# Latent products of an attention layer in two chunks, with the high halves of the probabilities first on ScalarE

### What is the reference?

```
xn = _layernorm(x)
q = _rms_norm(xn @ wq_a.T, q_norm_w) @ wq_b.T        # 32 heads of 128 + 64
kv_c, k_pe = split(xn @ wkv_a.T)                     # 64 + 64
k_nope, v = split(_rms_norm(kv_c, kv_norm_w) @ wkv_b.T)
scores = (q_nope . k_nope + rope(q_pe) . rope(k_pe)) / sqrt(192), causal
s = (softmax(scores) @ v) @ wo.T
g = _silu(_L0_ffn_ref(xn, ...))                      # base + top-2 of 8 low-rank experts
return x + s * g
```

### Which lines change?

The latent products of a block, one call at step 2 of the next block, become two: the first two query tiles of the unit at step 1, the other two at step 4. Each waits only for the transposes that it reads. The buffers of the transposes are freed by half blocks, the copies of the latent result go from step 3 to step 5, and the fillers are spread over other steps: only one output product of an iteration stays behind its last steps, where there were two, and seven instead of six run after the last step. In each step ScalarE makes the high half of the probabilities before, not after, the high halves of fillers and of the latent result; rope weights are still made ahead of it.

```
-    if s % 16 == 12 and pair + 2 < NP:
+    if s % 16 == 8 and pair + 2 < NP:
         out.append(("A", pair + 2))
...
-FFN_STEPS = [8, 9, 12, 13, 14, 16, 17, 20]
-OUT_STEPS = [29, 30, 1, 5, 6, 9, 13, 14]
+FFN_STEPS = [8, 10, 12, 13, 14, 16, 18, 20]
+OUT_STEPS = [30, 2, 5, 6, 10, 13, 16, 18]
-PV_STEP = 2
+PV_STEPS = [1, 4]
...
-DRAIN = [("out", NT * (NI - 1) + t) for t in range(2, NT)]
+DRAIN = [("out", NT * (NI - 1) + t) for t in range(1, NT)]
...  (SyncE)
-                free = ob - 1 if h == 0 else ob
+                last = ob - 2 if h == 0 else ob - 1
                 sp.wait_ge(s_pl, 2 * m + 2)
-                if free >= 1:
-                    sp.wait_ge(s_PV, free)
+                if last >= 0:
+                    sp.wait_ge(s_PV, 2 * last + 1 + m % 2)
...  (TensorE)
-            def times_latents(it, ob):
+            def times_latents(it, ob, half):
                 b = ob % B
-                for j in range(4):
+                for j in (half, half + 2):
                     pe.wait_ge(s_T[j], W(it, 16 * (ob + 1), 16 * OPI))
-                if ob >= 1:
+                if ob >= 1 and half == 0:
                     pe.wait_ge(s_o, W(it, ob, OPI))
-                for half in range(2):
-                    q0 = 2 * half
+                q0 = 2 * half
...
-                if s % 8 == PV_STEP and n > 8:
-                    times_latents(it, n // 8 - 1)
+                if s % 8 in PV_STEPS and n > 8:
+                    times_latents(it, n // 8 - 1, PV_STEPS.index(s % 8))
...  (ScalarE)
+                if n + 1 < NN:
+                    high_probs(it, n + 1)
                 for item in fillers(k, s - 1) if s else ():
                     if item[0] != "q":
                         high(it, item)
-                if s % 8 == PV_STEP + 1 and n > 8:
+                if s % 8 == PV_STEPS[1] + 1 and n > 8:
                     high_latent_out(it, n // 8 - 1)
-                if n + 1 < NN:
-                    high_probs(it, n + 1)
```

More of the change, by code:

```diff
@@ L83, in fillers @@
         out.append(("q", UPI * it + s // 4 + AHEAD))
-    if s in (4, 6) and it == 0:
-        out.append(("HT", s // 2 - 2))
+    if s in (4, 5) and it == 0:
+        out.append(("HT", s - 4))
     if s in FFN_STEPS and it == 0:
         out.append(("ffn", FFN_STEPS.index(s)))
-    if s in OUT_STEPS and (it or s >= SPI - 4):
-        out.append(("out", NT * (it if s >= SPI - 4 else it - 1) + OUT_STEPS.index(s)))
+    if s in OUT_STEPS and (it or s >= SPI - 2):
+        out.append(("out", NT * (it if s >= SPI - 2 else it - 1) + OUT_STEPS.index(s)))
     if s in M_STEPS:
@@ L507, in scores @@
                 mm.then_inc(s_S, 1)
-            def times_latents(it, ob):
+            def times_latents(it, ob, half):
                 b = ob % B
-                for j in range(4):
+                for j in (half, half + 2):
                     pe.wait_ge(s_T[j], W(it, 16 * (ob + 1), 16 * OPI))
-                if ob >= 1:
+                if ob >= 1 and half == 0:
                     pe.wait_ge(s_o, W(it, ob, OPI))
-                for half in range(2):
-                    q0 = 2 * half
[L518 to L527, removed]
+                q0 = 2 * half
+                for k in range(q0 + 2):
+                    c0 = q0 if k <= q0 else q0 + 1
+                    for n, (low, c) in enumerate(((0, ch), (0, cl), (1, ch))):
+                        first, second = low * (q0 + 1) + k, 2 * (q0 + 1) + low * (q0 + 2) + k
+                        for h in range(HP):
+                            src = turned(ob, h)[half]
+                            cols = src[:, first:second + 1:second - first, :] if k <= q0 else src[:, second, :]
+                            mm = pe.matmul(oBank[h * KL:(h + 1) * KL, c0 * P:(q0 + 2) * P],
+                                           c[:, b * NQ + k, :], cols, start=(k == 0 and n == 0),
+                                           stop=(k == q0 + 1 and n == 2))
                 mm.then_inc(s_PV, 1)
@@ L585, in _ @@
             for j, (kind, i) in enumerate(DRAIN):
-                if j == 2:
-                    times_latents(0, NO - 1)
+                if j in (1, 3):
+                    times_latents(0, NO - 1, j // 2)
                 fill[kind](0, i)
@@ L651, in high_latent_out @@
             def high_latent_out(it, ob):
-                act.wait_ge(s_PV, W(it, ob + 1, OPI))
+                act.wait_ge(s_PV, W(it, 2 * ob + 2, 2 * OPI))
                 act.activation(OTh[:, (ob // B) % GP, (ob % B) * S:(ob % B + 1) * S], oBank[:, :], ACT.Copy)\
@@ L788, in rope @@
                 pool.wait_ge(s_ql, W(it, u, UPI))
-                if u % 4 == 3 and u // 4 + 1 < NP:
-                    pool.wait_ge(s_wr, W(it, (u + 1) // 4 + 1, GP))
+                if u % 4 == 2 and u // 4 + 1 < NP:
+                    pool.wait_ge(s_wr, W(it, u // 4 + 2, GP))
                 pool.wait_ge(s_sw[i], W(it, 32 * (u // AHEAD), 32 * UPI // AHEAD))
@@ L1117, in _ @@
                 drain(0, item)
-                if j == 1:
+                if j == 2:
                     low_latent_out(0, NO - 1)
                 apply_gate(j)
-                if j == 1:
+                if j == 2:
                     for t in range(NT - GV, NT):
@@ L1125, in _ @@
                     link(ins)
-            apply_gate(NT - 2)
             apply_gate(NT - 1)
```

### What did one profiled run look like?

One profiled execution on the slowest core, in us unless ns is written; L12 is line 12 of the kernel. 1 busy time (PEld: TensorE's weight loads), 2 busy tenths in 40 slices (PEclk: granted clock), 3 DMA queues, 4 the chain that ended last, 5 costly groups with the idle time before them and its releaser, 6 DMA issues. The chain is left out here.

```text
span 573.5 us, 11057 instructions
## 1 busy us (share of the span) xinstructions
PE 476.6 (83%) x3088; PEld 373.9 (65%) x3088; DVE 434.5 (76%) x1350; ACT 390.3 (68%) x1049; POOL 370.0 (65%) x316
## 2 busy tenths in 40 slices
PE   4888789989887988898979988898889988997661
PEld 3766567767674767586747775777567756775540
DVE  6987776498776777778777877687777778886677
ACT  3533475477777767786878778677877778777540
POOL 0646645467676667677777776667767677776057
PEclk9999999999998999999999999899999999998797
DMA  7540064466848675787568665866587758755463
GB/s 288 176 116 1 14 143 96 103 123 138 152 97 174 141 155 97 149 185 142 110 137 192 134 117 120 179 129 123 122 176 152 136 110 155 148 111 102 78 194 146
DMA packets 197681, 76.90 MB, mean 134 GB/s; under 512 B 172816, under 2 KB 189840, under 8 KB 197520
## 3 DMA queue, kind: packets, MB, share of 16 engines
q1 hardware_dynamic: 197216, 75.54, 61.3%
q10 hardware_dynamic: 432, 1.00, 0.4%
HBM read 24.60 MB, written 2.10 MB: 47 GB/s over the span
## 5 line engine op out<-in xcount | busy, mean ns | idle before, releaser
L1062 DVE SCALAR_TENSOR_TENSOR probsHL<-bank,rinv,probsHL 128x128 f16<-128x128 f32 (+3 forms) x256 | 139.9, 546 | 49.3 <-ACT probsHL L685 44.7
L685 ACT ACTIVATE probsHL<-bank,rinv 128x128 f16<-128x128 f32 (+3 forms) x256 | 134.7, 527 | 52.3 <-DVE rinv L1070 40.1
L1054 DVE CUSTOM_DVE_ANT_0 bank<-bank,mask 128x128 f32<-128x128 f32 (+3 forms) x256 | 126.2, 493 | 46.1 <-PE bank L505 45.7
L818 POOL TENSOR_TENSOR ql<-q,qh 128x512 fp32r<-128x512 f32 x64 | 81.8, 1279 | 113.8 <-ACT qh L668 113.8
L674 ACT ACTIVATE bank<-bank,nmax 128x128 f32<-128x128 f32 (+3 forms) x256 | 127.9, 500 | 12.4 <-DVE nmax L1054 12.3
L505 PE MATMUL bank<-kTh,qh 128*128 128x128 f32 (+3 forms) x256 | 96.5, 377 | 26.4 <-DVE probsHL L1062 23.1
L792 POOL TENSOR_TENSOR q<-q,CQ 64x512 f32<-64x512 f32 x60 | 77.3, 1288 | 26.8 <-DMA qs<-q 22.1
L505 PEld LDWEIGHTS bank<-kTh,qh 128*128 128x128 f32 x256 | 48.9, 191 | 69.8 <-DVE probsHL L1062 49.4
L525 PE MATMUL bank<-probsT,ch 128*64 128x256 f16 (+1 forms) x768 | 64.4, 271 | 31.9 <-DMA probsT<-probsHL 31.9
L505 PE MATMUL bank<-kTl,qh 128*128 128x128 f32 (+3 forms) x256 | 83.6, 327 | 0.0
L505 PE MATMUL bank<-kTh,ql 128*128 128x128 f32 (+3 forms) x256 | 83.1, 325 | 0.0
(11 more groups left out here) (122 smaller groups left out, 877.2 us busy)
## 6 DMA issues: line engine op xcount, KB each, us to landing
Wbuf<-in_wp SPq DMA_DIRECT2D x64, 144.0 KB, 3.0
qs<-q SPq DMA_DIRECT2D x120, 64.0 KB, 2.2
Wbuf<-in_wp SPq DMA_DIRECT2D x64, 112.0 KB, 2.7
xin<-in_x SPq DMA_DIRECT2D x8, 256.0 KB, 5.1
probsT<-probsHL SPq DMA_TRANSPOSE x128, 4.0
Wbuf<-in_x SPq DMA_DIRECT2D x1, 2048.0 KB, 10.2
out<-acc SPq DMA_DIRECT2D x8, 256.0 KB, 2.0
Wbuf<-in_wb SPq DMA_DIRECT2D x1, 1024.0 KB, 8.8
```

The lines of the kernel that those rows point to most:

```text
L685: act.activation(PN[n // 2 % 4][:, f:f + w], sBank[n % 4][:, 0:w], ACT.Identity, scale=rinv[:, n // 2 % 4, n % 2:n % 2 + 1]).then_inc(s_ph, 1)
L818: pool.tensor_tensor(ql[u % 4][:, :], q32[u % AHEAD][:, :], qh[u % 4][:, :].bitcast(f32), ALU.subtract)\
L1054: dve.tensor_tensor_reduce(sBank[n % 4][:, 0:w], sBank[n % 4][:, 0:w], mask[:, S - w:S], 1.0, -MASKED, ALU.add, ALU.min, nmax[:, n % 8:n % ...
L1062: dve.scalar_tensor_tensor(out=dst[:, f + w:f + 2 * w], in0=sBank[n % 4][:, 0:w], scalar=rinv[:, n // 2 % 4, n % 2:n % 2 + 1], in1=dst[:, ...
```

### How long did it take before?

| | |
|---|---|
| profiled execution | 575.31 us, span 573.5 us |
| TensorE matmul | 476.6 us busy (83%) |
| VectorE | 434.5 us busy (76%) |
| ScalarE | 390.3 us busy (68%) |
| GpSimd | 370.0 us busy (65%) |
| mean granted TensorE clock | 0.972 |

### Faster or slower?

The kernel now needs 3.2% more time.

The changed kernel takes 597.16 us (median of 4 runs, 595.55 to 600.59) against 579.02 us beside it: ratio 1.0315, 95% interval 1.0268 to 1.0362. It is slower by 3%, where 558 us was predicted. The profiled execution took 597.45 us, with a span of 595.6 us.

The account below looks back on a forecast made before the run. TensorE was taken to bound the steady part. From 580.3 us, 31.9 us of transpose waits go, 7 us return at the score banks and 3 us at an output product: about 558 us, between 543 and 574.

Parts of the forecast that it names:

- the loop of the score banks: Scores to low half to next scores of that bank: 0.83 us slack per four-step unit, shortened a little by ScalarE's earlier high half.
- The 7 us that were to return at the score banks: Units with less TensorE work have less slack and wait for the score bank instead, returning 7 us of the saving.
- the 31.9 us of waits for transposes: TensorE's idle time ahead of the latent products, 30 stops; splitting these products should remove nearly all of it.
- Its margin: First 12 latent products need only transposes issued two steps earlier, about 3.5 us, which exceeds the longest stop of 1.9 us.
- The output product two steps behind its latent block: One output product stands two steps behind instead of three: eight iterations at about 0.4 us each, costing 3 us.

### Why was the prediction wrong?

**The main cause.** The prediction was 558 us, and the changed kernel took 597.16 us. ScalarE's new order makes it slower: in each step the high half of the probabilities before, not after, the high halves of fillers and of the latent result. With ScalarE's order of before put back, and everything else of the change kept, the kernel took 566.7 us, 2.8% less than the kernel before; as changed it took 597.16 us, 3.15% more. On top of the rest of the change the order thus costs 1.0315 / 0.9718, about 6% (30.5 us between the two times themselves). Alone in the kernel before it cost 2.6% (595.63 us).

**The step that failed.** The prediction said that the high half moved forward on ScalarE shortens the loop of the score banks a little. It lengthened the loop. The step left out what the high half waits for: it needs the inverse row sums, which VectorE makes only after ScalarE's exponential. The same passage (step 29 into 30) in two traces shows it. First the changed kernel, timeline: start us, us, engine, line, operation, idle before:

```profile
320.39 0.19 ACT L673 ACTIVATION_READ_ACCUMULATOR bank<-bank,nmax 128x1 f32 x1
...
320.82 0.16 DVE L1069 TENSOR_SCALAR rinv<-bank 128x2 f32<-128x2 f32 x1
...
321.01 0.58 ACT L684 ACTIVATE probsHL<-bank,rinv 128x384 f16<-128x384 f32 x1 [0.43 <-DVE rinv L1069]
...
321.49 0.59 ACT L652 ACTIVATE OTh<-bank 128x512 fp32r<-128x512 f32 x1
...
322.12 0.69 DVE L1074 TENSOR_TENSOR OTl<-bank,OTh 128x512 fp32r<-128x512 f32 x1 [0.87 <-ACT OTh L652]
...
322.72 0.61 DVE L1061 SCALAR_TENSOR_TENSOR probsHL<-bank,rinv,probsHL 128x384 f16<-128x384 f32 x1
...
322.86 0.80 PE L452 MATMUL bank<-Mh,OTh 128*128 128x512 f32 x1 [1.74 <-DVE OTl L1074]
```

And with ScalarE's order put back:

```profile
307.85 0.23 ACT L673 ACTIVATION_READ_ACCUMULATOR bank<-bank,nmax 128x1 f32 x1
...
307.94 0.62 ACT L652 ACTIVATE OTh<-bank 128x512 fp32r<-128x512 f32 x1
...
308.32 0.16 DVE L1069 TENSOR_SCALAR rinv<-bank 128x2 f32<-128x2 f32 x1
...
308.51 0.58 ACT L684 ACTIVATE probsHL<-bank,rinv 128x384 f16<-128x384 f32 x1
...
308.60 0.69 DVE L1074 TENSOR_TENSOR OTl<-bank,OTh 128x512 fp32r<-128x512 f32 x1
...
309.20 0.61 DVE L1061 SCALAR_TENSOR_TENSOR probsHL<-bank,rinv,probsHL 128x384 f16<-128x384 f32 x1
...
309.34 0.50 PE L452 MATMUL bank<-Mh,OTh 128*128 128x512 f32 x1 [0.74 <-DVE OTl L1074]
```

Count from the end of the exponential's last part (320.58 and 308.08). The high half starts 0.43 us later in both: the new order brings it forward by nothing here, because ScalarE now stands idle for the inverse, where the order of before made the latent copy in that time. The latent copy itself moves from ahead of the high half to behind it. VectorE, which has the low half of that copy next in its own order, stands still for 0.87 us, and the low half of the probabilities, which frees the score bank, is held behind it: it starts 2.14 us after the exponential instead of 1.12. The output product of TensorE starts 2.28 us after it instead of 1.26. Both are 1.02 us late from one exchange of places.

It is the same over the whole kernel. Worked out from the starts in these two traces (tiles 16 to 255, means, counted from the last exponential of a pair of tiles), the high half of a pair's first tile starts 0.61 us later with the new order and 0.62 us with the order of before, that of the second tile 2.58 and 2.45 us. The low halves start 1.88 instead of 1.50 us, and 3.38 instead of 3.15 us.

The Trainium skill ("PSUM — Partial Sum Buffer", section "Engine vs sequencer instructions") says that the queues of ScalarE and VectorE are strictly first in, first out. This trace agrees: the probabilities' high half was done at 321.59, and VectorE took it up at 322.72, behind the copy that it waited for. No run changed VectorE's order; whether ScalarE's new order would pay if VectorE too took the probabilities first is open.

**How it adds up.** VectorE's waits for ScalarE's copies follow the time: 12.4 us (10.1 merged weights, 2.3 latent) at 566.7 us with the old order, 30.1 us (19.3 merged, 10.0 absorbed, 0.8 latent) at 586.41 us with only the latent copy put first, 50.0 us at 597.16 us. The waits with the old order, where none for the absorbed weights is listed:

```profile
DVE Ml L963 <- ACT Mh L648: 10.1, 7, 2.1
...
DVE OTl L1074 <- ACT OTh L652: 2.3, 2, 1.2
```

By ratios, the late latent copies cost 1.0315 / 1.0085, about 2.3%, and the late copies of merged and absorbed weights 1.0085 / 0.9718, about 3.8%.

**What was right, and what was not in it.** With the old order on ScalarE the rest of the change, the split of the latent products with the moved fillers, does save time: it gave 2.8%, and 566.7 us lies inside the range predicted. No run separates the split from the fillers. The terms of the sum did not come out, though, so that the time lies in the range is in part luck. The 7 us that were to return at the score banks did not (18.0 us of waits with the old order, 23.1 us before). And the prediction said that nearly all of the 31.9 us of waits for transposes should go, since the first chunk's transposes are issued two steps earlier. With the old order 24.0 us remained:

```profile
PE bank L524 <- DMA probsT<-probsHL: 24.0, 11, 3.4
```

All 11 stops stand ahead of a first chunk, and none ahead of a second. The first chunk needs transposes that were issued two steps earlier, but it also runs one step earlier, at step 1 and not 2. Its margin grew by one step, half of the 3.5 us that the prediction gave for two, and that does not exceed the longest stop of 1.9 us. Six of the 11 stops last near 3 us. One of them, in the timeline of that kernel:

```profile
307.44 0.48 DVE L1061 SCALAR_TENSOR_TENSOR probsHL<-bank,rinv,probsHL 128x256 f16<-128x256 f32 x1 [0.21 <-ACT probsHL L684]
...
310.93 0.74 POOL L781 TENSOR_TENSOR QWl<-Wbuf,QWh 128x256 fp32r<-128x256 f32 x1
...
311.74 0.33 SPq L292 DMA_DIRECT2D Wbuf<-in_wp  x1
...
313.26 1.23 SPq L330 DMA_TRANSPOSE probsT<-probsHL  x1
...
316.68 0.42 PE L524 MATMUL bank<-probsT,ch 128*64 128x256 f16 x2 [3.03 <-DMA probsT<-probsHL]
```

The probabilities were ready at 307.92, but SyncE issued their transpose at 313.26, behind weight loads that stand ahead of it in SyncE's order. The first of these loads waits for GpSimd's part of the absorbed weights, done at 311.67. The change itself put it there when it moved the absorbed weights from step 12 to step 8 of each 16. The transpose of this place, one in eight, is issued 0.81 us after its probabilities are ready in the kernel before and 4.05 us in this one (means, worked out from the two traces). The margin counted steps of the program, not the state of the queue that issues the transposes. This is read from the traces; no run tested it.

**The output product two steps behind its latent block** was sized at 3 us. The output products waited 16.1 us in the changed kernel and 8.5 us with the old order, against 1.9 us before. Its place is a smaller cause beside the order: with it moved to step 0 of the next iteration and the new order kept, the kernel still took 591.05 us (ratio 1.0150), as TensorE's wait for score banks rose by 14.5 us. With the old order the same move gave 562.02 us (0.9679 against 0.9718), which the intervals do not tell from nothing, although the wait for the transposes fell from 24.0 to 4.5 us: that for a score bank rose from 18.0 to 26.0 us.

**The clock.** The mean granted clock of the changed kernel was 0.937 to 0.947, against 0.949 to 0.972 for the kernel before and 0.962 to 0.979 with ScalarE's order put back. In the profiles it goes with a large part of the difference: of the 29.0 us between the spans with the new and the old order (595.6 and 566.6), 17.8 us are more busy time of TensorE and 11.2 us more idle time. But it is a consequence of TensorE's stops, and the time does not come back with it alone. With TensorE kept at work in its two long stops, the one behind the drain of the merged weights and the one at the first output product, the clock was 0.966 to 0.976, no lower than in the kernel before, and the kernel still took 593.96 us, by the ratios 0.9% less than without that work; about 5 us of the added work ran past the end of the waits, so the clock may be worth some 10 us by this estimate. And ScalarE's new order alone, in the kernel before, cost 2.6% with the clock hardly lower (0.950 to 0.963 beside 0.957 to 0.966).

### What carries over to other kernels?

Before an operation is moved forward on an engine with a fixed order, look at what it waits for: if its input comes back from another engine, work that is ready belongs in that wait, ahead of it. Then follow what was moved back to the engine that takes it up, since that engine may hold the very result that was to come sooner behind it. And a change of several parts is best timed part by part: here ScalarE's order took about 6%, and the rest gave 2.8%.

### What did the runs show of the hardware?

The clock fell behind a stop of TensorE. Around one stop of the changed kernel (the stop, the 3 us behind it, and a stretch after that; the last values of a line are the granted clock, the DMA share and GB/s):

```profile
306.89:308.88 1.99, 0.01 (x1) 0.00 (x0) 0.80 (x2) 1.61 (x4) 1.83 (x2) 1.00 0.00 0
308.88:311.90 3.02, 3.02 (x8) 2.40 (x9) 2.39 (x7) 1.70 (x4) 2.94 (x3) 0.56 0.44 82
312.90:313.90 1.00, 1.00 (x12) 0.93 (x13) 0.62 (x3) 0.76 (x3) 0.00 (x0) 1.00 0.64 126
```

TensorE stood still for 1.99 us at the granted clock 1.00 (2.4 GHz), then worked without a break at a mean of 0.56, most of it at the lower level (1.2 GHz), and was back at 1.00 from 312.90 us on. Not every stop did this: in the kernel before, a stop of 1.51 us was followed by 3 us at 1.00. The Trainium skill ("TensorE: Matmul & The Clock Gate", section "What's actually happening") says that the throttled state is the default and that activity releases it; the kernel with products put into its two long stops agrees, with 0.974 against 0.937. What was not expected is that only 0.9% of the time came back with it.
